# Identity matmuls in the waits of TensorE, in a four-layer transformer kernel on eight cores

## The edit

A helper, `keep_busy`, multiplies the identity (read as bf16, 128 x 256 values, its columns taken twice) by itself into a PSUM bank that nobody reads before it is next written. Each call has no wait and signals nobody. The calls stand at the start, ahead of and behind the transposes at the heads of the experts, delta and lookup layers, ahead of the wait for the stored blocks, around the four joins of unit 0, and around the last transposes and projection of the delta loop. In the layers that follow another, 16, 13 and 12 stand ahead of the transposes. With the second sequence the wait for the previous lookup FFN is also taken earlier. On one core this makes 156 added matmuls.

```diff
--- before.py
+++ after.py
@@ -253,7 +253,9 @@
                     mm.then_inc(lut_mm, 1)
 
                 pe.wait_ge(ident_loaded, 16)
+                keep_busy(pe, C, banks[1], 5)
                 norm_transpose(pe, C, w, banks[0], xn_ready, xnT_psum)
+                keep_busy(pe, C, banks[1], 4)
                 pe.wait_ge(qkv_loaded, 16 * len(qkv_loads))
                 project_qkv(pe, C, w["xnT"], banks, xnT_ready, qkv_mm)
                 for c in range(n_tasks):
@@ -316,6 +318,13 @@
         nc.all_engine_barrier()
 
 
+def keep_busy(pe, C, bank, n):
+
+    ones_and_zeros = C["ident"].bitcast(BF16)
+    for _ in range(n):
+        pe.matmul(bank, ones_and_zeros[:, 0:P], spread(ones_and_zeros, 1, 2), start=True, stop=True)
+
+
 def norm_stats(dve, x, w, stats, aggr, var_ready):
 
     for t in range(NT):
@@ -858,7 +867,9 @@
     def _(pe):
         if arrived:
             pe.wait_ge(*arrived["experts"])
+        keep_busy(pe, C, banks[3], 16)
         norm_transpose(pe, C, w, banks[0], xn_ready, xnT_psum)
+        keep_busy(pe, C, banks[3], 2)
         pe.wait_ge(xnT_ready, 1)
         for t in range(NT):
             for k in range(KD):
@@ -1358,7 +1369,9 @@
         if arrived:
             pe.wait_ge(*arrived["delta"])
             pe.wait_ge(*arrived["folded"])
+        keep_busy(pe, C, banks[7], 13)
         norm_transpose(pe, C, w, banks[0], xn_ready, xnT_psum)
+        keep_busy(pe, C, banks[7], 2)
         pe.wait_ge(xnT_ready, 1)
         for t in range(NT):
             for k in range(KD):
@@ -1444,6 +1457,9 @@
                 project(7)
                 scores(0)
                 transpose_queries(0)
+                if has_prev:
+                    pe.wait_ge(prev_done, NT)
+                keep_busy(pe, C, banks[4], 8)
                 pe.wait_ge(u_stored, 16)
             elif n > 2:
 
@@ -1451,9 +1467,13 @@
             pe.wait_ge(silu_g_ready, n - 1)
             open_gate(n)
         project(8)
+        keep_busy(pe, C, banks[4], 5)
         join32(0)
+        keep_busy(pe, C, banks[4], 3)
         blocks64(0)
+        keep_busy(pe, C, banks[4], 3)
         join64(0)
+        keep_busy(pe, C, banks[4], 2)
         block128(0)
         decays(1)
 
@@ -1554,9 +1574,13 @@
                 project_output(n - 1)
         last = len(units) - 1
         pe.wait_ge(gatedT_ready, last)
+        keep_busy(pe, C, banks[5], 7)
         transpose_gated(last)
         pe.wait_ge(x_added, last)
+        keep_busy(pe, C, banks[5], 3)
         project_output(last)
+        if has_next:
+            keep_busy(pe, C, banks[5], 4)
 
     @block.scalar
     def _(act):
@@ -2035,7 +2059,9 @@
 
     @block.tensor
     def _(pe):
+        keep_busy(pe, C, banks[5], 12)
         norm_transpose(pe, C, w, banks[0], xn_ready, xnT_psum)
+        keep_busy(pe, C, banks[5], 3)
         pe.wait_ge(xnT_ready, 1)
 
         def up(n):
```

## What the kernel has to compute

```python
x = x + attention(_layernorm(x), wq, wk, wv, wo)      # 32 heads of 8, 8 key heads, rotary, causal softmax
x = x + experts(_layernorm(x), Wr, Wg, Wu, Wd, ...)   # top 2 of 8 experts and a shared one, INTER 128
x = x + delta(_layernorm(x), qkv_w, g_w, b_w, gk_w, conv_w, out_norm_w, o_w)
x = x + lut_ffn(_layernorm(x), lut, gate_idx, up_idx, down_idx)   # weights are lut[idx], INTER 688

# delta: 16 heads of 128; q, k, v pass a causal convolution of 4 taps and silu, and then
def step(Sstate, inp):
    q_t, k_t, v_t, a_t, b_t = inp
    Sstate = Sstate * a_t[..., None, None]
    v_pred = jnp.einsum('bhk,bhkv->bhv', k_t, Sstate)
    delta = (v_t - v_pred) * b_t[..., None]
    Sstate = Sstate + jnp.einsum('bhk,bhv->bhkv', k_t, delta)
    return Sstate, jnp.einsum('bhk,bhkv->bhv', q_t, Sstate)
```

## The kernel as it stood

| | |
|---|---|
| Time, median of 3 | 577.95 us (577.1 to 617.57) |
| Profiled execution, its own time | 576.09 us |
| Its span | 574.4 us (the cores: 568.3 to 574.4) |
| Mean granted TensorE clock of the cores | 0.91 to 0.919 |
| Busy: TensorE, VectorE, ScalarE, GpSimd | 462.5, 416.3, 320.4, 116.6 us |

### One profiled run, no edit

One profiled execution on the slowest core, in us unless ns is written; L12 is line 12 of the kernel. 1 busy time (PEld: TensorE's weight loads), 2 busy tenths in 40 slices (PEclk: granted clock), 3 DMA queues, 4 the chain that ended last, 5 costly groups with the idle time before them and its releaser, 6 DMA issues. The chain is left out here.

```text
span 574.4 us, 10855 instructions; the slowest of 8 cores (568.3 to 574.4 us)
## 1 busy us (share of the span) xinstructions
PE 462.5 (81%) x3696; PEld 350.2 (61%) x3696; DVE 416.3 (72%) x1197; ACT 320.4 (56%) x954; POOL 116.6 (20%) x127
## 2 busy tenths in 40 slices
PE   2575897796877789998887976958699899999777
PEld 1354675695562367686665755956585577767555
DVE  2775795684689868888776966857799678887421
ACT  1232893483862548776556943628732668775411
POOL 3000200670210012432400005812100122242100
PEclk9999899696987969999987996979989899999979
DMA  7783788000010300000000000000200200000000
GB/s 172 173 187 85 229 246 281 26 1 1 5 48 0 74 1 1 2 19 2 2 0 1 2 2 1 0 2 4 47 0 38 55 2 1 2 2 2 1 0 18
DMA packets 29846, 24.92 MB, mean 43 GB/s; under 512 B 17440, under 2 KB 28000, under 8 KB 29024
## 3 DMA queue, kind: packets, MB, share of 16 engines
q1 hardware_dynamic: 27408, 22.33, 15.1%
q10 hardware_dynamic: 2384, 1.90, 1.1%
HBM read 21.23 MB, written 3.00 MB: 42 GB/s over the span
## 5 line engine op out<-in xcount | busy, mean ns | idle before, releaser
L1249 POOL TENSOR_TENSOR work<-work,neg_half 128x4 f32<-128x4 f32 x16 | 16.5, 1031 | 112.2 <-DVE work L1994 112.2
L1354 PE MATMUL bank<-g_w,work 128*128 128x512 f32 x56 | 30.9, 692 | 10.1 <-DVE work L1904 4.6
L1904 DVE TENSOR_TENSOR work<-work 128x110 f32<-128x110 f32 (+20 forms) x236 | 38.5, 241 | 0.1
L250 PE MATMUL bank<-lut_one_hot,lut_diag 128*32 128x344 bf16 (+1 forms) x648 | 25.0, 308 | 14.2 <-DVE lut_one_hot L273 14.2
L1471 PE MATMUL bank<-o_w,work 128*128 128x256 f32 x128 | 32.2, 397 | 2.3 <-ACT work L1692 2.3
L1752 DVE SCALAR_TENSOR_TENSOR work<-bank,conv_w,work 128x253 f32<-128x253 f32 (+2 forms) x72 | 29.3, 474 | 6.1 <-ACT work L1569 6.0
L273 DVE TENSOR_SCALAR lut_one_hot<-lut_index_bf,lut_values 128x2752 bf16<-128x2752 bf16 (+1 forms) x28 | 22.1, 853 | 15.4 <-DMA lut_index_bf<-scratch_index 15.4
L250 PEld LDWEIGHTS bank<-lut_one_hot,lut_diag 128*32 128x32 bf16 x648 | 18.8, 100 | 21.2 <-issue 16.0
L1752 DVE SCALAR_TENSOR_TENSOR work<-psum_scores,conv_w,work 128x253 f32<-128x253 f32 (+2 forms) x72 | 29.1, 474 | 3.3 <-ACT work L1569 3.3
L349 PE MATMUL psum_scores<-ident,work 128*128 128x128 f32 x28 | 7.7, 411 | 27.9 <-DVE work L340 27.9
L1218 POOL TENSOR_TENSOR work<-work 128x512 f32<-128x512 f32 x16 | 21.5, 1341 | 41.8 <-ACT work L1612 41.8
(11 more groups left out here) (278 smaller groups left out, 1299.6 us busy)
## 6 DMA issues: line engine op xcount, KB each, us to landing
qkv_w<-in_qkv_wT SPq DMA_DIRECT2D x1, 3072.0 KB, 23.9
lut_index_bf<-scratch_index SPq DMA_DIRECT2D x16, 172.0 KB, 4.6
gate_up<-in_gate_up SPq DMA_DIRECT2D x1, 2304.0 KB, 12.5
g_w<-in_g_wT SPq DMA_DIRECT2D x1, 2048.0 KB, 26.1
o_w<-in_o_wT SPq DMA_DIRECT2D x1, 2048.0 KB, 15.6
lut_index_bf<-scratch_index SPq DMA_DIRECT2D x12, 128.0 KB, 3.8
down<-in_down SPq DMA_DIRECT2D x1, 1152.0 KB, 18.6
work<-scratch_kk SPq DMA_DIRECT2D x8, 128.0 KB, 2.6
```

Source lines behind the costliest of these rows:

```text
L250: mm = pe.matmul(out, diag[:, v, part, :], hot[:, (PASSES * c + v) % HOTS, a:b], start=(v == 0 and part == 0), stop=(v == PASSES - 1 and p ...
L1249: pool.tensor_tensor(rms, rms_b, C["neg_half"][:, 0:DREP], ALU.pow).then_inc(rms_ready, 1)
L1354: mm = pe.matmul(gate_bank[n], w["xnT"][:, k, chunk(c)], C["g_w"][:, k, g * 512:(g + 1) * 512], start=(k == 0), stop=(k == KD - 1))
L1904: dve.tensor_tensor(out, a, b, op).then_inc(inv_part[part], 1)
```

## Timing with the edit

The kernel now needs 1.1% less time.

The changed kernel takes 572.36 us (median of 6, 570.89 to 590.57) against 578.91 us before (577.1 to 617.57, 6 executions). The ratio is 0.9887, with a 95% interval of 0.9858 to 0.9915: faster, by 1.1% or about 6.5 us. Some executions of each kernel were disturbed and are left out of the ratios.

A forecast was written before the change was run, and what follows sets the result against it. Where the change acts, TensorE was taken to bound the kernel through its clock. Of about 26 us recovered, 17 on the path less 2.2, 1 and 2 gave about 12 us gain, so 566 us, range 558 to 575.

The forecast's parts named there:

- fillers hold the clock: At experts' and delta heads, first joins, delta loop's end and lookup FFN, added matmuls recover about 26 us of excess.
- The way to 590 us: At heads and joins, fillers don't hold the clock, take 0.43 us each, lose about 12 us; over 2% slower: chance 0.06.
- two thirds of it, 17 us, lie on the path: Over all places counted, 17 of about 26 us shorten the kernel; GpSimd limits the experts, VectorE behind the delta heads.
- fillers without a gap cost 2.2 us in the second sequence: Ahead of the second sequence's first join, 8 + 5 fillers take 2.8 us against a 0.55 us wait: 2.2 us lost.
- 1 us is lost in the first sequence because the 16 fillers start only when the experts' weights are in: At the first sequence's experts' head, 16 fillers start only once the weights are in, which may cost 1 us.
- remaining drops cost 2 us: At no named place, clock drops that remain after the change take 2 us off the gain.

## Afterwards

### Why the prediction was right, and which term was too large

The prediction was 566 us in a range of 558 to 575, against 577.95 before; measured were 572.36 us and a ratio of 0.9887 (0.9858 to 0.9915). The direction and the range held. The gain of 12 us was about twice the measured 6.5 us. The main cause of the small gain: of 26 us of TensorE's clock that came back, only 11 us shortened a stretch, as elsewhere the next stage waited for another engine or a new drop took the time back. Against the 11 us, two stretches got 5 us longer: 3.5 in the second delta layer, and 1.6 at the start, where kernels with the same start differ by as much.

The fillers are the added identity matmuls. A stretch is the time between the first matmuls of two stages, as the median of the eight cores in one profiled execution. The clock lost is the shortfall of the granted clock times the length.

**That fillers hold the clock: right.** The excess of slow matmuls was put at 26 us. The clock lost fell from (1 - 0.913) x 572.4 = 50 us to (1 - 0.9585) x 567.4 = 24 us, by 26 us. That the two numbers are equal is in part luck: 3.3 us were counted at each delta head, and between the second one and its first join the clock lost stayed as it was (4.8 and 5.0 us), while both attentions, of which only the first part of the second was counted, gave back 2.4 and 1.5 us. At the head of the last lookup FFN eight matmuls went from 3.78 to 1.99 us and the stretch to the end from 18.83 to 16.33 us, 2.5 of the 2.7 us counted there. The way to 590 us, by which the fillers would not hold the clock and would each take 0.43 us, didn't come about: twelve took 2.75 us.

**That two thirds of it, 17 us, lie on the path: the term that failed.** The stretches that got shorter give 11 us. This is the main reason why the gain was half the forecast: most of the recovered clock didn't shorten what the next stage waited for.
- The experts' heads were counted at 3 us each. Taking their 18 fillers out left the kernel at 571.5 us and the stretches from the router to the delta head at 30.12 and 30.34 us, against 30.36 and 29.76: nothing in the first sequence and 0.6 us in the second. Where the clock was held at 1.00, TensorE did the first 36 expert matmuls in 4.6 instead of 6.4 us and then waited 1.67 us for VectorE, which was late with the routing and the split behind it. The prediction named GpSimd as the engine to be waited for, and the wait was for VectorE; GpSimd comes in only in that two small operations of the routing took 0.73 and 1.08 us beside its multiplications, and 0.36 and 0.18 on a core with a slow head.
- The delta heads were counted at 3.3 us each. Taking their 15 fillers out cost 4.2 us for both (576.58 us; 3.1 us by the ratios to before); by stretches, with the experts ahead of them, 2.6 and 1.4 us.
- From the first join to the next attention 3.2 us for the join and part of 4 for the loop's end were counted; 2.7 us came. Attention then began about 1.1 us faster on five of the eight cores (its first transposed scores came 7.64 us after its start instead of 8.76; on the other three this was so before), but its last projection ran slower on seven of the eight (on one, 1.73 and 1.70 us instead of 1.13 each; no core was slow before), so the stretch stayed at 48.2 us. In the kernel with the waits behind the delta head filled too, where two cores were slow at the projection, it took 46.8 us.

The Trainium skill ("TensorE: Matmul & The Clock Gate", Terms) estimates the price of a throttled clock as the throttled time times the part of the clock withheld. As time of this kernel the traces don't bear it out: by that product 26 us came back, and the kernel became 6.5 us faster.

**That fillers without a gap cost 2.2 us in the second sequence: right.** With the 8 and 5 fillers ahead of the first join taken out of that sequence, the stretch from the delta head to this join went from 71.60 to 69.45 us, and the kernel took 569.04 us.

**That 1 us is lost in the first sequence because the 16 fillers start only when the experts' weights are in: wrong.** The attention stretch of the first sequence, which ends behind them, was 46.81 us against 47.06, and the transposes still waited 0.66 us for VectorE behind the 16 fillers.

**That remaining drops cost 2 us: too low, as two neighbouring places alone took 3 us.** In the second delta layer, waits of 1.00 and 1.69 us ahead of the products of the keys and of 3.37 us ahead of the lookup matmuls had been left open. On core 2 the products took 3.58 us, where they had taken 2.05 before, and the first 16 lookup matmuls 6.73 instead of 5.13. On all eight cores together the new loss is that of the products, about 1.5 us on each; the lookup matmuls were slow in part before too, with 5.1 us on five cores and 6.6 on three. With these waits filled by 4, 7 and 13 fillers and the 8 and 5 ahead of the join taken out, they took 2.05 and 3.72 us, the stretch fell on to 66.37 us, and the kernel took 566.11 us, a ratio of 0.9765 (0.9653 to 0.9876). So that stretch is where the loss behind the gain lay: 68.10 us before, 71.60 with the change, 66.37 with its waits filled and its needless fillers out.

Open: why the products of the keys in the second sequence ran at full clock on all eight cores before and at little more than half on all eight after the change (3.3 to 3.5 us from their start to the next matmul, instead of 1.9). The waits alone don't decide it: before, 1.05 to 1.10, 1.00 and 1.68 us stood there on the eight cores, after 1.10, 1.00 and 1.69, and in the first sequence, behind waits of 1.00 and 1.67 us in either kernel, the same products were slow on seven of the eight cores before and fast on five after. Nor is it only because their head ran fast: with the head's fillers out they were still slow on 5 of 8 cores. The start of the first attention moved from 57.5 to 59.1 us in the profiled executions, and kernels with the same start had it anywhere from 57.5 to 59.1 us; with the start's fillers out the kernel took 572.71 us, with an interval of 1% to either side, so nothing was shown of them.

### What to carry to other kernels

Price a recovered clock by the stretch behind it: look up what the next stage waits for once TensorE is fast, as VectorE with its routing was here, and count the excess of the slow matmuls only where TensorE is waited for. Put fillers only into waits that the timeline shows, shorter than the wait (12 took 2.75 us of 3.14), and compare each occurrence of a loop or of a sequence: the same 13 (8 and 5 ahead of a join) cost 2.2 us in the second sequence, where TensorE had work queued. After such a change list the groups of matmuls of all cores again, since a drop can stand at a new place, and fill the wait ahead of it too.

### What the runs showed of the hardware

A clock drop came behind waits that are short one by one: 1.10, 1.00 and 1.69 us of idle time, with matmuls between them, stood ahead of key products at little more than half speed on all eight cores of the changed kernel. Filling the last two was enough to have them at full clock on all eight. Such waits don't bring a drop each time: behind 1.05 to 1.10, 1.00 and 1.68 us the kernel before had the same products at full clock on all eight.

The Trainium skill ("TensorE: Matmul & The Clock Gate", "HAM oscillation — how this bites in real kernels") tells of a kernel in which each burst of matmuls starts cold behind a long wait for DMA. The trace of the kernel before agrees at the last lookup FFN, where the wait was for VectorE: 3.14 us of waiting, then 3.78 us for what takes 1.89 later.

Products of zeros and ones that nobody reads hold the clock: on core 3 of the changed kernel it was 1.00 from 548.9 to 555.2 us, behind 15 such matmuls, where the kernel before had 0.59 on its slowest core at this place.

Where the drop falls differs between cores that run the same program. In one execution of the changed kernel the first twelve expert matmuls of the first sequence took 1.55 us on three cores, 2.4 on one and 2.7 on four, from their start to the next matmul.
